# Four table lookups issued behind a split, the low-part pass last in each bank, and two of four activations on ScalarE

**Trace summary.** How to read it: one execution, slowest core, us unless ns; L and a number is a source line. 1 busy time by engine, 2 the same in 40 slices (tenths; PEclk the granted TensorE clock), 3 DMA queues, 4 the chain that set the end, 5 groups by cost and what they waited for, 6 DMA issues and landing times.

```text
span 627.5 us, 10388 instructions
## 1 busy us (share of the span) xinstructions
PE 603.0 (96%) x2993; PEld 467.8 (75%) x2993; DVE 562.9 (90%) x1201; ACT 530.5 (85%) x1730; POOL 367.1 (58%) x322
## 2 busy tenths in 40 slices
PE   0899999999999999999999999999999999999998
PEld 0786777777777778777777877777877777776675
DVE  3598989897999999998999999999999999999994
ACT  2386888897989898989989898989898998999682
POOL 6875858496858575757567675757575330335500
DMA  5654322322322223231322232222323110401000
GB/s 159 169 131 123 85 63 81 88 63 69 73 70 65 61 67 73 56 84 44 80 60 57 69 74 65 69 60 67 73 54 72 52 48 5 172 7 53 16 0 1
DMA packets 70160, 43.62 MB, mean 70 GB/s; under 512 B 48627, under 2 KB 55219, under 8 KB 69974
## 3 DMA queue, kind: packets, MB, share of 16 engines
q1 hardware_dynamic: 63258, 39.09, 23.5%
q0 software_dynamic: 5120, 1.29, 2.3%
q10 hardware_dynamic: 1724, 2.56, 1.3%
HBM read 39.57 MB, written 2.07 MB: 66 GB/s over the span
## 4 chain that ended last, share of the span: by engine, by line
PE 75%; POOL 8%; DVE 6%; DMA 5%; issue 2%; SPq 2%; ACT 2%; DVEq 0%; ACTq 0%; POOLq 0%
PE l L962 19%; PE l L964 18%; PE l L963 18%; PE l L892 7%; POOL looked L507 4%; POOL rows L516 3%; PE l L918 2%; DMA rows<-scratch 2%; DVE cur L781 2%; PE l L900 1%; PE l L901 1%; PE l L902 1%; PE l L1005 1%; ACT prod L655 1%; DMA looked<-table,raw_ids 1%
## 5 line engine op out<-in xcount | busy, mean ns | idle before, releaser
L655 ACT ACTIVATE prod<-l,e_tile 128x128 f32<-128x128 f32 x1536 | 452.9, 525 | 31.0 <-PE l L964 24.2
L962 PE MATMUL l<-w_lo,cur_hi 128*128 128x512 f32 (+1 forms) x640 | 279.6, 437 | 2.2 <-issue 1.0
L964 PE MATMUL l<-w_hi,cur_hi 128*128 128x512 f32 (+1 forms) x640 | 247.1, 386 | 0.0
L963 PE MATMUL l<-w_hi,cur_lo 128*128 128x512 f32 (+1 forms) x640 | 246.9, 386 | 0.0
L781 DVE TENSOR_REDUCE cur<-prod 128x64 f32<-128x1664 f32 (+1 forms) x128 | 234.7, 1834 | 0.1
L811 DVE SCALAR_TENSOR_TENSOR acc<-l,e_tile,acc 128x128 f32<-128x128 f32 x704 | 201.2, 342 | 23.9 <-PE l L964 23.5
L516 POOL TENSOR_TENSOR rows<-rows 117x512 f32<-117x512 f32 x105 | 135.4, 1298 | 93.5 <-DMA rows<-scratch 92.9
L507 POOL DMA_INDIRECT looked<-table,raw_ids x150 | 147.1, 981 | 35.7 <-issue 30.7
L962 PEld LDWEIGHTS l<-w_lo,cur_hi 128*128 128x128 f32 x640 | 120.2, 188 | 43.6 <-ACT prod L655 8.6
L963 PEld LDWEIGHTS l<-w_hi,cur_lo 128*128 128x128 f32 x640 | 120.5, 188 | 36.6 <-issue 16.6
L964 PEld LDWEIGHTS l<-w_hi,cur_hi 128*128 128x128 f32 x640 | 120.1, 188 | 24.6
(11 more groups left out here) (104 smaller groups left out, 337.8 us busy)
## 6 DMA issues: line engine op xcount, KB each, us to landing
rows<-scratch SPq DMA_DIRECT2D x120, 234.0 KB
looked<-table,raw_ids POOLq DMA_INDIRECT x160, 4.6
rows<-f SPq DMA_DIRECT2D x1, 2496.0 KB, 10.4
e_block<-e_tile SPq DMA_DIRECT2D x128, 9.8 KB
rows<-scratch_first SPq DMA_DIRECT2D x12, 117.0 KB
gram<-f SPq DMA_DIRECT2D x1, 1344.0 KB, 9.9
scratch<-looked SPq DMA_DIRECT2D x15, 72.0 KB, 2.3
gram<-f ACTq DMA_DIRECT2D x1, 768.0 KB, 4.9
```

What stands on the lines that cost most here:

```text
L655: last = nc.scalar.activation(prod[:, par, :, r * FB + j], bank[:, j * M:(j + 1) * M], ACT.Copy, scale=e_tile[:, i % 2, q, f:f + 1])
L962: nc.tensor.matmul(out, hi, w1_lo[:, cols], start=True, stop=False)
L963: nc.tensor.matmul(out, lo, w1_hi[:, cols], start=False, stop=False)
L964: nc.tensor.matmul(out, hi, w1_hi[:, cols], start=False, stop=True).then_inc(layer2_bank, 1)
```

**Starting point.**

| | before |
|---|---|
| median of 3 runs | 628.84 us (627.0 to 629.01) |
| profiled execution | 629.38 us, span 627.5 us |
| TensorE (PE) busy | 603.0 us (96%) |
| VectorE (DVE) busy | 562.9 us (90%) |
| ScalarE (ACT) busy | 530.5 us (85%) |
| GpSimd (POOL) busy | 367.1 us (58%) |
| PE waits for POOL's `pair_lo` (L900, L527) | 1.8 us in total, once |
| PE waits for DVE's first `cur_lo` (L962, L739) | 0.3 us in total, once |
| PE waits for DVE's `h1_lo` (L1031, L856) | 0.9 us in total, once |

**Computes.**

```python
e = jnp.stack([tbl_f[ids[:, f]] for f in range(39)], axis=1)   # (512, 39, 16)
x0 = xk = e
for W in (f0, f1, f2):          # (39*39,128), (128*39,128), (128*39,128)
    z = einsum('bfd,bgd->bfgd', x0, xk).reshape(b, f*g, d)
    xk = einsum('bpd,pm->bmd', z, W)
    outs.append(xk)
h = concat([concat(outs, 1).sum(-1), dense_ctx], 1)            # (512, 400)
h = maximum(h @ W_top1 + b_top1, 0)                            # 400 -> 512
h = maximum(h @ W_top2 + b_top2, 0)                            # 512 -> 256
y = h @ W_top3                                                 # 256 -> 1
```

**Patch.** Of the ten lookups of group 5, which stood between the products of group 4, the last four now stand behind the first low part of group 4's pairs and ahead of group 5's first product. In every bank the pass with the low part of the first layer comes third instead of second, and at the start of a group TensorE waits for the high part first and for the low part only ahead of the first bank's third pass. In the first dense layer the full values of chunks 2 and 3 are made by ScalarE, behind its four high parts, instead of by VectorE.

```diff
+AFTER_SPLIT = 4
+H1_BY_VECTOR = 2
@@ GpSimd
             for i in range(NG - 1):
                 ahead = list(range(LQ)) if 0 < i < NG - 2 else []
+                if i == SPLIT_FROM - 1:
+                    ahead = ahead[:LQ - AFTER_SPLIT]
                 if i == SPLIT_FROM:
                     split_ws()
                 for c in range(NC1):
                     if i >= SPLIT_FROM and c in SPLIT_LO_AT:
                         split_pairs(i, SPLIT_LO_AT[c])
+                    if i == SPLIT_FROM and c == 0:
+                        for q in range(LQ - AFTER_SPLIT, LQ):
+                            gather(i + 1, q)
                     make_pairs(i + 1, c)
                     for q in ahead[:2]:
                         gather(i + 2, q)
@@ ScalarE, behind the four h1_hi
+            for c in range(H1_BY_VECTOR, H1 // P):
+                nc.scalar.activation(h1[:, c, :], ring(TAIL + c)[:, :], ACT.Relu,
+                                     bias=bt1[:, c:c + 1]).then_inc(h1_by_scalar, 1)
@@ VectorE
                 dve.wait_ge(h1_hi_made, c + 1)
-                nc.vector.tensor_scalar(h1[:, c, :], ring(TAIL + c)[:, :], bt1[:, c:c + 1], 0.0, ALU.add,
-                                        ALU.max).then_inc(h1_made, 1)
-                dve.wait_ge(h1_made, c + 1)
+                if c < H1_BY_VECTOR:
+                    nc.vector.tensor_scalar(h1[:, c, :], ring(TAIL + c)[:, :], bt1[:, c:c + 1], 0.0, ALU.add,
+                                            ALU.max).then_inc(h1_made, 1)
+                    dve.wait_ge(h1_made, c + 1)
+                else:
+                    dve.wait_ge(h1_by_scalar, c - H1_BY_VECTOR + 1)
                 nc.vector.tensor_tensor(h1_lo[:, c, :], h1[:, c, :], h1_hi[:, c, :].bitcast(F32),
                                         ALU.subtract).then_inc(h1_lo_made, 1)
@@ TensorE
-                if n == 0:
-                    pe.wait_ge(lo_made, 1)
-                if n == FIRST_T or n >= GT and q == 0:
-                    pe.wait_ge(lo_made, of_group(i))
+                half_through = 1 if n == 0 else of_group(i) if n == FIRST_T or n >= GT and q == 0 else 0
+                wait(pe, hi_made, half_through)
...
                     nc.tensor.matmul(out, hi, w1_lo[:, cols], start=True, stop=False)
-                    nc.tensor.matmul(out, lo, w1_hi[:, cols], start=False, stop=False)
-                    nc.tensor.matmul(out, hi, w1_hi[:, cols], start=False, stop=True).then_inc(layer2_bank, 1)
+                    nc.tensor.matmul(out, hi, w1_hi[:, cols], start=False, stop=False)
+                    if b == 0:
+                        wait(pe, lo_made, half_through)
+                    nc.tensor.matmul(out, lo, w1_hi[:, cols], start=False, stop=True).then_inc(layer2_bank, 1)
```

More of the change, by code:

```diff
@@ L295, in cin_tower @@
         h1_made = sem("h1_made")
+        h1_by_scalar = sem("h1_by_scalar")
         h1_lo_made = sem("h1_lo_made")
```

**Forecast.** TensorE was taken to bound the kernel's middle, so delays there reach the end. From 628.84 us, 4.4 lost in group 4 (closed gap included), less 0.9 in the tail and 0.3 for pass order, gave 632.0 us, range 630.0 to 634.2.

**Effect.** New time over old: 1.0064, so slower.

The changed kernel takes 631.53 us (median of 6 runs, 630.03 to 633.38) against 627.16 us for the kernel before (median of 6 runs, the three of the table before among them): ratio 1.0064, 95% interval 1.0039 to 1.0089. It is slower by about 4 us. The profiled execution of after took 630.03 us, with a span of 628.2 us.

A forecast was written before the change was run, and what follows sets the result against it.

The forecast's parts named there:

- The closed gap: Before group 4's first split layer-1 matmul: TensorE's 1.77 us wait for GpSimd's low part closes, 1.8 us gained.
- the first low part ready some 5 us sooner: GpSimd, group 4: with four lookups of about 1.3 us taken from in front, the low part comes some 5 us sooner.
- The lookups were to end some 5.3 us later: GpSimd, group 5's last lookups: end at about 142.5 instead of 137.17; group 5's first product begins near 152, not 146.74.
- The chain from the last lookup to the product: Group 5's rows: landing, write to scratch and load, 9.57 us from last lookup to first product, move along with the lookups.
- about 4.4 us later behind the third split: TensorE, group 4: third low part moves from 160.48 to 165.8, taken at about 166.0 instead of 161.61.
- Later groups were to have slack: GpSimd after group 4: slack there means the 4.4 us delay neither grows nor comes back.
- The tail: End of the kernel: ScalarE takes two of four full values, TensorE's 0.9 us wait for the last low part goes.
- The new pass order: First groups: the new order of the pass removes at most the 0.3 us wait for their low part.

**Why the prediction was right in sum, and where its terms were off.**

What decides: with the four lookups behind the first low part, GpSimd starts the next group's products some 7 us later, as it waits there for the rows of those lookups, and the next two low parts stand behind that wait in its stream. TensorE loses 5.36 us to them. With the four lookups put back alone, and the pass order and ScalarE's activations left as changed, the kernel took 626.29 us, 0.9968 (0.9942 to 0.9994) of the kernel before; with them moved it took 631.53 us, 1.0064 (1.0039 to 1.0089). In the traces the way from group 4's first split to its third is 24.52 us with the lookups moved and 19.16 us with them in the old place (the same in a second trace of the kernel before, and with the lookups put back). Of the 5.36 us, 3.57 us lie ahead of the second split, where TensorE waited 3.41 us, and 1.79 us between the second split and the third.

The whole span, cut in four at the first split of group 4, the third split, and the start of the first dense layer's high parts (us, from the timelines):

| | before, second trace | lookups put back | after |
|---|---|---|---|
| to the first split | 139.60 | 140.49 | 139.04 |
| first to third split | 19.16 | 19.16 | 24.52 |
| third split to ScalarE's `h1_hi` | 454.02 | 454.13 | 454.19 |
| `h1_hi` to the store of y | 10.18 | 8.92 | 8.92 |
| store of y at | 622.96 | 622.70 | 626.67 |

The loss is all in the second line (+5.36), the tail gives back 1.26, and the long middle is equal to 0.2 us. The first line goes up and down by more than 1 us from execution to execution.

Point by point:

- **The closed gap was to gain 1.8 us.** This step failed. The 1.77 us wait stood in the first trace of the kernel before and not in the second, an execution of 626.33 us, where the low part was ready 0.34 us ahead of TensorE. So the gain is there only in executions in which GpSimd's earlier stretch happens to run late; how many these are was not counted (the timings of the kernel before lie between 626.06 and 632.81 us). The difference of the medians, 4.4 us, is near that of after to the second trace (3.71 us at the store of y) and far from that to the first (626.67 - 625.99 = 0.68 us). The prediction took one profile's wait for a property of the kernel. It also had the first low part ready some 5 us sooner; counted from group 4's first product it ended 2.4 us sooner, as GpSimd met the two waits of the next point.
- **The lookups were to end some 5.3 us later, and the next product with them.** The mechanism was right, the size too small. From group 4's first product to group 5's first product took 28.10 and 27.64 us in the two traces of before and 35.09 us after, 6.99 and 7.45 us more. Some 5 us are the work that now stands ahead of the last lookup, and 2.2 us are waits that GpSimd, running ahead, met there (1.27 for rows, 0.91 for ScalarE's high part). With only two lookups behind the low part the kernel still took 1.0037 (1.0010 to 1.0064) of the kernel before: the number of lookups matters little, the work ahead of the last one does.
- **The chain from the last lookup to the product was to move along.** Right: from the end of the last lookup to the product it was 9.57 us before and 9.13 us after.
- **TensorE was to be about 4.4 us later behind the third split, the closed gap included.** Set against a TensorE that has no gap, as in the second trace of before, that was a forecast of 6.2 us; 5.36 us were measured. Third low part and third split stood one right behind the other, as predicted, but at 163.42 and 163.56 instead of 165.8 and 166.0: GpSimd began group 4's products at 114.68 in this execution, and at 118.64 in the trace that the prediction read. The wait seen is only 3.41 us, as TensorE then ran at half clock until 158.5 and came late by itself; but with two lookups behind, where the clock stayed up, a second wait of 1.50 us took the place of the slow stretch, and the third split came 8.62 us behind the second, against 8.66 us after. So the third low part sets this loss, whichever fills the time. The prediction named no half clock.
- **Later groups were to have slack, so that the delay neither grows nor comes back.** Right for this kernel, by the table. With low parts moved ahead of the late products, though, TensorE got through group 4 on time and a loss came back in the next group: it waited 2.42 us with group 4's second and third low part moved, and 2.55 us with group 5's first moved as well, 631.10 us in all, 1.0047 (1.0021 to 1.0073) of the kernel before. In the second of these the delay can be followed from late products to the next group's late lookups and rows. But in both, the moved low parts also held GpSimd, until ScalarE's high parts were there, for 2.34 us in the first and for 2.32 and 0.44 us in the second; that is as much as TensorE's wait. So these two orders bring no gain over the kernel before, and whether another order would make the move free stays open.
- **The tail was to gain 0.9 us.** It gained 1.26 us, from 10.18 to 8.92. TensorE's wait for the last low part is gone; its 0.89 us in the profile was counted from the modelled end of a pass.
- **The new pass order was to gain at most 0.3 us.** Nothing contradicts it; that wait of 0.3 us was missing in the second trace of before too. With the 1.77 us wait taken off, the first split of group 4 comes at 140.57 and 139.60 us in the two traces of before and at 139.04 to 140.86 us in the five traces with the new order: no gain can be seen.

The sum (+3.2 us forecast, +4.4 us measured between the medians) came out near because the gain that wasn't there and a stall that was somewhat smaller than forecast worked against each other. That the time itself is within 0.5 us (632.0 and 631.53) is luck besides: the prediction started from 628.84 us, the median of three runs, and the median of six is 627.16.

GpSimd stood still for 9.14 us while the operand of its second low part had been ready since 144.91. The Trainium skill says in "Trainium Architecture — The Big Picture", section "Inside one NeuronCore", that each engine has its own instruction stream and that they meet only through semaphores; the trace agrees: the ready low part, behind the waiting product in the same stream, began only at 153.47.

**What to carry to other kernels.**

An instruction put later in a stream that an engine works in order, as GpSimd does here, delays everything that its result feeds, by the work that now stands ahead of it and not by its own length (some 5 us here, for two lookups as for four). Follow that result (here over its landing, a write and a load, 9 us) to the next instruction of the same stream that waits for it, and see what else is held behind. A single wait in one profile is worth a second look at another execution before its length is put down as a gain. An instruction moved ahead of a wait waits for its own operands there, and what stands behind it waits too (2.34 us here); look up when they are ready before moving it.

**What the runs showed of the hardware.**

Waits of TensorE of nearly the same length were followed by a fall of the granted clock in some runs and not in others: behind 3.41, 2.42 and 2.55 us it fell to 0.50, behind 2.65, 1.77 and 1.50 us it stayed at 1.0. In the runs with two lookups behind the split and with three low parts moved it also fell in the third layer's stage, to 0.83 on average between 580 and 590 us, at no longer wait than in the others (1.36 us at 581 and 582 us; 1.32 to 1.37 in all seven traces). Of 37 timings of the kernel before, taken beside the experiments, six were over 630 us (630.6 to 632.81), and their mean granted clock was 0.992 to 0.997; they have no trace, so what went before the fall in them isn't known. The windows of the run with two lookups behind the split, over its 2.65 us wait:

```profile
153.00:154.00 1.00, 0.00 (x0) 0.00 (x0) 1.00 (x2) 0.55 (x3) 0.98 (x2) 1.00 0.23 28
154.00:155.00 1.00, 0.00 (x0) 0.00 (x0) 1.00 (x5) 0.00 (x0) 1.00 (x1) 1.00 0.32 70
155.00:156.00 1.00, 0.79 (x4) 0.69 (x5) 1.00 (x1) 0.00 (x0) 1.00 (x2) 1.00 0.48 178
156.00:157.00 1.00, 1.00 (x6) 0.83 (x5) 0.74 (x1) 0.12 (x1) 0.84 (x2) 1.00 0.00 0
```

At 0.50, that is 1.2 GHz, passes of 512 columns start 0.43 us apart (156.09, 156.52, 156.95 in the kernel after), at 1.0, 2.4 GHz, 0.23 us apart. The Trainium skill gives 426.7 and 215.7 ns for back-to-back matmuls of 512 columns in "TensorE: Matmul & The Clock Gate", section "Wait — 56ns, not 53.3ns?": the trace agrees at the low level and is a little above it at the high one.
